# A graph attention layer on one core: the sum over the edges one step later, the exponentials ahead of the beginnings

### What does this kernel compute?

```python
h = jnp.maximum(_layernorm(x, axis=-1), 0.0)
wh = jnp.matmul(h, weight).reshape(n, H, OUT_PER_HEAD)       # n = 8192, H = 4, 32 per head
logit_parent = jnp.einsum('nhf,hf->nh', wh, a_src)
logit_child = jnp.einsum('nhf,hf->nh', wh, a_dst)
e = jax.nn.leaky_relu(logit_parent[:, None, :] + logit_child[None, :, :], 0.2)
att = jax.nn.softmax(jnp.where(adj[..., None] > 0, e, NEG_BIG), axis=1)
out = x + jnp.einsum('njh,jhf->nhf', att, wh).reshape(n, -1)
```

### Which lines change?

`add_up` leaves the end of TensorE's step, where it worked on the tile whose shares were made in that step. It now comes in the step after, behind `return_child` of the next tile and ahead of the packing. In ScalarE's step, `exponentials` now comes before `keep_begin` in place of after it. No other engine's order changes, and every operation is done as often as before.

```diff
+    SUMMED = 6
@@ ScalarE, step
                     if converting:
                         take_sign(now, nk % 2, 2 * n + nk // 2, q)
                         keep_positive(now, nk % 2, q)
+                    if q == SCALAR_CHUNKS[0] and is_tile(attended):
+                        exponentials(attended)
                     if q == SCALAR_CHUNKS[0] and is_tile(listed):
                         keep_begin(listed, fk % 2)
-                    if q == SCALAR_CHUNKS[0] and is_tile(attended):
-                        exponentials(attended)
@@ TensorE, step
                 attended, ak, _ = at(i, r, ATTENDED)
+                added, dk, _ = at(i, r, SUMMED)
                 if is_tile(attended):
                     return_child(attended, ak)
+                if is_tile(added):
+                    add_up(added, dk % 2)
                 if is_tile(packed):
                     begin_words(packed, nk % 2)
                     pack(packed, nk % 2, (0, 1))
...
                 if is_tile(listed):
                     record_edges(listed, fk)
-                if is_tile(attended):
-                    add_up(attended, ak % 2)
```

### What did one profiled run look like?

How to read it: one execution, slowest core, us unless ns; L and a number is a source line. 1 busy time by engine, 2 the same in 40 slices (tenths; PEclk the granted TensorE clock), 3 DMA queues, 4 the chain that set the end, 5 groups by cost and what they waited for, 6 DMA issues and landing times.

```text
span 813.8 us, 13003 instructions
## 1 busy us (share of the span) xinstructions
PE 605.3 (74%) x2710; PEld 380.4 (47%) x2757; DVE 663.4 (82%) x2670; ACT 559.2 (69%) x679; POOL 445.4 (55%) x397
## 2 busy tenths in 40 slices
PE   0685777787778877788778877787777877778755
PEld 0662344454445454455444445445454544445444
DVE  8735888888888888888888888888888888888874
ACT  1899886767767677676777768667776777766500
POOL 3002665656556566566655666556665666655660
PEclk9898788877888778887787877878788787887875
DMA  9999999999999999999999999999999999999110
GB/s 261 407 323 348 417 413 415 411 416 414 415 409 404 408 409 400 389 415 390 411 391 393 411 388 412 387 400 402 392 410 388 413 389 390 411 387 378 34 36 12
DMA packets 69043, 299.09 MB, mean 368 GB/s; under 512 B 11940, under 2 KB 29477, under 8 KB 36259
## 3 DMA queue, kind: packets, MB, share of 16 engines
q1 hardware_dynamic: 47522, 277.17, 85.5%
q0 software_dynamic: 12288, 17.55, 6.2%
q10 hardware_dynamic: 9216, 4.20, 1.8%
HBM read 298.78 MB, written 8.52 MB: 378 GB/s over the span
## 4 chain that ended last, share of the span: by engine, by line
PE 44%; DVE 21%; ACT 20%; issue 11%; DVEq 1%; ACTq 1%; POOL 1%; POOLq 0%
PE summed L1230 16%; PE words L1193 15%; DVE edge L732 9%; ACT edge L523 8%; ACT edge L529 7%; PE words L1182 5%; PE summed L1231 3%; DVE work L920 2%; PE small L1215 2%; ACT expd L596 2%; DVE exp_sum L890 1%; PE small L1202 1%; DVE work L832 1%; DVE share_more L904 1%; DVE share_edge L910 1%
## 5 line engine op out<-in xcount | busy, mean ns | idle before, releaser
L475 POOL DMA_INDIRECT near_all<-table,index x320 | 359.7, 1124 | 161.0 <-issue 161.0
L523 ACT ACTIVATE edge<-adj_ring 128x2048 bf16<-128x2048 f32 x128 | 243.5, 1903 | 40.6 <-ACT out_stage L601 40.1
L1193 PE MATMUL words<-edge,eye_bits 128*128 128x512 bf16 x978 | 262.1, 404 | 9.6 <-ACT edge L529 5.4
L529 ACT ACTIVATE edge<-edge 128x2048 bf16<-128x2048 bf16 x128 | 244.4, 1910 | 4.0
L1230 PE MATMUL summed<-work,eye 128*128 128x128 f32 x640 | 150.8, 418 | 90.0 <-DVE work L920 90.0
L481 POOL DMA_INDIRECT near_all<-table,index x64 | 78.9, 1233 | 186.4 <-issue 142.6
L1230 PEld LDWEIGHTS summed<-work,eye 128*128 128x128 f32 x640 | 132.1, 309 | 102.3 <-DVE work L920 102.2
L1193 PEld LDWEIGHTS words<-edge,eye_bits 128*128 128x128 bf16 x1024 | 102.1, 114 | 139.3 <-issue 40.6
L732 DVE TENSOR_SCALAR edge<-adj_ring 128x2048 bf16<-128x2048 f32 x128 | 156.5, 1223 | 0.0
L583 ACT ACTIVATE found<-small 128x1 f32<-128x1 f32 x64 | 10.9, 171 | 155.1 <-PE small L1202 155.1
L767 DVE MAX8 found<-words 128x8 int32<-128x256 f32 x256 | 91.1, 419 | 3.5 <-PE words L1193 3.5
(11 more groups left out here) (103 smaller groups left out, 789.9 us busy)
## 6 DMA issues: line engine op xcount, KB each, us to landing
adj_ring<-in_adj_dram SPq DMA_DIRECT2D x256, 1024.0 KB, 9.2
near_all<-table,index POOLq DMA_INDIRECT x384, 5.7
table<-near_all SPq DMA_DIRECT2D x4, 1056.0 KB, 11.1
out_dram<-out_stage ACTq DMA_DIRECT2D x64, 64.0 KB, 7.2
att_all<-in_L_gnn_att_weight_dram SPq DMA_DIRECT2D x1, 128.0 KB, 3.6
w_aug<-in_L_gnn_weight_dram SPq DMA_DIRECT2D x1, 64.0 KB, 1.8
x_all<-in_x_dram SPq DMA_DIRECT2D x4, 0.5 KB, 9.6
table<-mean_stage SPq DMA_DIRECT2D x1, 0.5 KB
```

The costliest lines, as they stand in the source:

```text
L475: pool.indirect_dma_start(near[k][:, s, :], None, table, bass.IndirectOffsetOnAxis(ap=index[k][:, s:s + 1].bitcast(U32), axis=0), bounds_c ...
L523: nc.scalar.activation(edge[b][:, q * CHUNK:(q + 1) * CHUNK], adj_ring[:, b * CHUNKS + q, :], ACT.Sign) \
L529: nc.scalar.activation(edge[b][:, q * CHUNK:(q + 1) * CHUNK], edge[b][:, q * CHUNK:(q + 1) * CHUNK], ACT.Relu).then_inc(edges_by_scalar, 1)
L1193: done = nc.tensor.matmul(words[b][:, h * BANK:(h + 1) * BANK], eye_bits[:, c, :], edge[b][:, at:at + BANK], start=False, stop=(c == BITS ...
```

### How long did it take before?

| | before |
|---|---|
| time, median of 3 runs | 814.8 us (814.61 to 815.87) |
| time of the profiled execution | 815.65 us |
| its span | 813.8 us |
| TensorE matmul / weight load busy | 605.3 us (74%) / 380.4 us (47%) |
| VectorE busy | 663.4 us (82%) |
| ScalarE busy | 559.2 us (69%) |
| GpSimd busy | 445.4 us (55%) |
| mean granted clock of TensorE | 0.807 |
| HBM traffic over the span | 378 GB/s |

### What was expected?

The prediction took the path through TensorE and VectorE as the bound: 1.6 us a step of waits, cut to 0.35 (some 20 us) by later packing, then to 14 us by transfers, 11 taken: 804 us, between 794 and 817.

### Faster or slower?

The edit saved 3.4% of the run time.

The changed kernel takes 788.2 us (median; 786.9 to 789.6) beside 815.3 us for the kernel before, now the median of four runs: a ratio of 0.9661, 95% interval 0.9646 to 0.9676.

The account below looks back on a forecast made before the run.

Parts of the forecast that it names:

- Two waits of VectorE go, and a wait for the shares comes: Middle steps: VectorE's waits for returned terms (49.2 us) and exponentials (45.7 us) end; its wait moves to the picked shares.
- VectorE pays for both waits alike: Middle steps: VectorE pays twice, for returned terms and exponentials; removing both waits takes away some 1.6 us a step.
- TensorE starts its packing 0.8 us later: TensorE's middle step: the moved sum waits for its operand and the product with x joins it, delaying packing about 0.8 us.
- The forecast's way to a slower kernel: TensorE's later start and lower granted clock eat over 0.35 us; steps grow about 0.15 us, to about 824 us; slower 0.22.
- The engines would give 0.35 us a step, 20 us in all: Middle: after TensorE's later start, earlier picked shares leave about 0.35 us a step, some 20 us in 58 steps.
- a wait of 0.32 was counted as saved: TensorE's sending of shares: it was free for them 0.32 us before 410.51, so they go out at about 411.0.
- 0.45 was counted: Shares from TensorE to VectorE: sent at about 411.0, done by 411.45, where VectorE formerly picked them up at 411.83.
- The transfers stand in the way: Middle's DMA: 412 GB/s full, 392 with gaps, so not much over 2% of 700 us, 14 us, available; 11 taken.

### Why the time fell by more than forecast

The forecast was 804 us, 11 us less than before, between 794 and 817; the changed kernel takes 788.2 us, 27.2 less. The main cause of the gain is ScalarE's order: with the exponentials moved alone, ahead of ScalarE's copy of the beginnings, the kernel took 793.1 us beside 815.6, a gain of 22.4 us. With TensorE's sum moved alone it took 878.2 us. The rest, 793.1 to 788.2, comes when the sum is moved too, and nearly all of it lies in the last steps. In the middle, 58 steps of one tile each, the transfers set how much of the gain arrives.

The step that failed is the size of what the transfers leave: it was put at 14 us, of which 11 were taken, and 22.4 us were measured. With it, the last steps were put at nothing, without a reason, and gave 4.9 us. The middle's shortfall of 11.4 us and these 4.9 make up the 16 us between 804 and 788.

**Two waits of VectorE go, and a wait for the shares comes: right.** VectorE waited 49.2 us for the returned terms, the product on TensorE that brings the sixth slot's logit terms back to their rows, and 45.7 us for the exponentials; 0 and 3.5 us remain. In the changed kernel VectorE waits 21.0 us for the shares that TensorE sends, as forecast.

**VectorE pays for both waits alike: wrong.** The prediction added the two up as one gain of 1.6 us a step, of which TensorE's later start then eats the larger part. Ending the one for the exponentials paid. Before, TensorE made the beginnings 6.21 us after VectorE's product, and VectorE picked the shares up at 8.97 (means of 58 steps): 2.76 us later, filled with the exponentials, their sums, the shares and a conversion of 1.22 us, all held by ScalarE's queue behind the beginnings. With both parts and half of the transfers (the second half of each adjacency chunk not loaded) the same stretch is 1.35 us (6.71 to 8.06), because that work is done while TensorE still packs. That takes 1.41 us out of the loop from one product of VectorE to the next, and the beginnings, 0.50 us later, give part of it back: 0.91 us. The steps did fall from 11.37 to 10.49 us there. Ending the wait for the returned terms by moving the sum paid nothing in the middle: alone, the move made the steps 1.12 us longer. What that wait would be worth if it ended without a later packing was not tried.

**TensorE starts its packing 0.8 us later: right in kind.** In the changed kernel it starts 0.65 us later (4.00 us after VectorE's product, for 3.35), and with half of the transfers 0.58 us. With the sum moved alone it was 1.09 us (4.44), at a granted clock of 0.77 where it was 0.80 before, and there the delay goes round the loop: steps of 12.50 us in place of 11.38. With the exponentials moved too it hardly shows: steps are 10.49 us with both parts and half of the transfers, 10.23 with the exponentials alone and half of the transfers, and with whole transfers both take about 638 us for the 58 steps. The forecast's way to a slower kernel, a lower clock that eats the gain, did not come: 0.80 before and 0.81 after in the middle.

**The engines would give 0.35 us a step, 20 us in all: too small by more than half.** Measured without the transfers' bound, with both parts, it is 0.88 to 0.90 us a step, some 52 us in 58 steps (660.26 less 608.13). The 0.35 was read from one step. Against it, the means of the 58 steps have the beginnings 0.50 us later and not 0.8; from the beginnings to the sending of the shares 1.00 us in place of 1.47, where a wait of 0.32 was counted as saved; and 0.35 us from there until VectorE has the shares, where 0.45 was counted. These three make up the difference. The time did not show this error, since the transfers bound the kernel first; but 20 us would have been too little for the 22.4 measured as well.

**The transfers stand in the way: right, and this term set the time, but it was put at 14 us in place of 22.4.** It was worked out as a little over 2% of 700 us from two stretches of 20 us, 412 GB/s with the DMA full and 392 with gaps. The mean of these two is 402, which to 412 is 2.5%, or some 16 us of the 660 us that the 58 steps took (their mean is 11.38 us, not 11.6). So about 5 us were lost in rounding down and in taking 11 of the 14. Over the 58 steps the mean before was 400 GB/s, and the changed kernel ran at 413. What takes 660 us at 400 GB/s takes 639 at 413, about 21 us less; 22.4 was measured. The other 5 to 6 us are the difference between two stretches and the whole middle. That the transfers are the bound is shown: with half of them the changed kernel took 756.5 us, and the kernel before 816.5, no less than with all. The Trainium skill, HBM Reference, section Specifications (TRN2), states about 425 GB/s for a core that streams alone. This trace stays a little below it: 413 GB/s over the middle, single slices at 419.

**The last steps: left out.** No adjacency is loaded there, TensorE packs little or nothing, and the sum itself stood in front of the product that returns the terms. VectorE's row that takes them, in a step before, and in one after:

```profile
794.94 0.20 DVE L864 TENSOR_TENSOR logit<-small,parent 128x44 f32<-128x44 f32 x1 [2.85 <-PE small L1215]
```

```profile
769.60 0.20 DVE L865 TENSOR_TENSOR logit<-small,parent 128x44 f32<-128x44 f32 x1 [0.72 <-PE small L1216]
```

VectorE's wait fell from 2.85 to 0.72 us there, and the last of these steps from about 7.8 to 6.0 us each; the stretch behind the 58 steps from 58.05 to 53.19 us. With the exponentials moved alone it took 57.6 us, so 4.4 of the 4.9 us come with the sum's move, which earns nothing in the middle. With the sum moved alone the stretch took 56.1 us: its first two steps, in which TensorE still packs, were 1.6 and 2.2 us longer than before, and the later ones shorter.

### What carries over to other kernels?

In an engine that works in order, ask of each instruction when its input is there: one that waits late for another engine holds back all that stands behind it, and its price is found on the engine that waits for the held one. The length of a wait in the list does not say what ending it brings; it depends on what else the move delays. The two here looked alike (49.2 and 45.7 us): ending the second by ScalarE's order alone made the kernel 2.8% faster, and ending the first by the sum's move alone made it 7.6% slower. To size a bound of transfers, take the mean rate over the whole steady stretch against the rate of stretches that wait for nothing but transfers, and count the first and last steps for themselves.

### What was not expected of the hardware?

A DMA share of 1.00 over the 58 steps did not mean that the transfers were the bound: the kernel before ran at that share with 400 GB/s and gained nothing when they were halved (816.5 us). The landing time tells the two apart better here: 9.2 us for 1 MB while the engines set the pace, 17.9 us in the changed kernel and 19.8 with the exponentials moved alone, where the transfers did.

TensorE's granted clock moved with the order of work: 0.77 over the 58 steps with the sum moved alone, 0.80 before, 0.88 with the exponentials alone and half of the transfers (95 to 690 us), for nearly the same matmuls. A part of what this is worth can be read where TensorE's own order is the same, with half of the transfers in the kernel before and then with the exponentials moved alone. The matmuls of the sum in the two pages (in all, and mean ns of one; ten in a tile):

```profile
L1231 PE MATMUL summed<-work,eye 128*128 128x128 f32 x640 | 151.2, 419 | 89.5 <-DVE work L921 89.5
```

```profile
L1231 PE MATMUL summed<-work,eye 128*128 128x128 f32 x640 | 117.6, 347 | 90.1 <-DVE work L921 90.1
```

Ten of them take 0.7 us less, and packing begins 0.79 us earlier after VectorE's product (2.56 for 3.35). VectorE's wait for the returned terms fell with it, from 48.7 to 20.8 us, though the sum still stands in front of them. So part of what the exponentials' place brings without the transfers' bound comes through a faster TensorE. Which part of the steps' 1.16 us this is was not measured by itself.
